# Position-bias indices broadcast once through TensorE, the bias built in two halves, and the zero rows stored right behind the counts

**Profile.** How to read it: one execution, slowest core, us unless ns; L and a number is a source line. 1 busy time by engine, 2 the same in 40 slices (tenths; PEclk the granted TensorE clock), 3 DMA queues, 4 the chain that set the end, 5 groups by cost and what they waited for, 6 DMA issues and landing times.

```text
span 334.4 us, 9567 instructions
## 1 busy us (share of the span) xinstructions
PE 277.8 (83%) x3525; PEld 240.9 (72%) x3525; DVE 245.7 (73%) x529; ACT 192.1 (57%) x418; POOL 158.5 (47%) x211
## 2 busy tenths in 40 slices
PE   0199479989999798889677898939999999999963
PEld 0185357767777676666477797939999999999951
DVE  1444689999999899999744368946898899884552
ACT  1535457777777477777464639504645455454632
POOL 4002287888887779898836658400000000001772
PEclk9999969999999799999678999978999999999995
DMA  7981254424243433333300011222223322310364
GB/s 267 220 184 25 50 161 129 121 84 120 85 119 84 121 99 110 101 100 112 103 27 17 18 54 65 97 83 50 70 73 76 78 74 68 73 40 25 94 166 119
DMA packets 39328, 31.44 MB, mean 94 GB/s; under 512 B 17271, under 2 KB 38202, under 8 KB 39027
## 3 DMA queue, kind: packets, MB, share of 16 engines
q1 hardware_dynamic: 37459, 25.07, 28.4%
q0 software_dynamic: 1536, 3.67, 3.5%
q10 hardware_dynamic: 288, 2.10, 1.6%
HBM read 18.70 MB, written 7.33 MB: 78 GB/s over the span
## 4 chain that ended last, share of the span: by engine, by line
PE 50%; DVE 11%; issue 9%; DMA 9%; POOL 8%; ACT 7%; SPq 3%; POOLq 0%; DVEq 0%; ACTq 0%
PE p_s L1530 8%; PE p_t L1530 7%; PE p_v L1559 6%; PE p_qk L1559 6%; PE p_qk L1032 6%; POOL w1d L1279 4%; DVE sc L862 4%; PE p_v L1047 3%; PE p_x L1116 3%; DMA sorted_tokens<-xhl,slot 2%; PE p_t L1074 2%; DVE kc L841 2%; DMA xhl<-n_L_conv_rel_coords_dram 2%; PE p_n L1108 1%; ACT q L675 1%
## 5 line engine op out<-in xcount | busy, mean ns | idle before, releaser
L1444 DVE TENSOR_TENSOR hp<-hf,hp 128x384 f16<-128x384 f32 x78 | 44.2, 574 | 28.5 <-ACT hf L1323 28.5
L1279 POOL DMA_INDIRECT w1d<-sorted_outputs,row x16 | 15.5, 972 | 99.6 <-DMA sorted_outputs<-yo 95.0
L1320 ACT ACTIVATE hp<-p_t 128x384 f16<-128x384 f32 x38 | 18.7, 492 | 35.8 <-PE p_t L1530 35.8
L1320 ACT ACTIVATE hp<-p_s 128x384 f16<-128x384 f32 x40 | 19.6, 491 | 27.5 <-PE p_s L1530 27.5
L539 POOL TENSOR_SCALAR rstd<-mv 128x1 f32<-128x1 f32 x32 | 7.1, 222 | 47.6 <-DVE mv L831 41.3
L1530 PE MATMUL p_t<-tokT,w1d 128*128 128x128 f16 (+1 forms) x360 | 23.9, 227 | 5.6 <-DMA tokT<-sorted_tokens 5.6
L1032 PE MATMUL p_qk<-xnT,wT 96*128 96x128 f32 x192 | 26.8, 293 | 0.0
L1530 PEld LDWEIGHTS p_t<-tokT,w1d 128*128 128x128 f16 (+1 forms) x360 | 22.6, 102 | 5.8 <-issue 5.8
L1032 PEld LDWEIGHTS p_qk<-xnT,wT 96*128 96x128 f32 x192 | 24.7, 205 | 0.5 <-issue 0.2
L533 POOL TENSOR_TENSOR sc<-sc,mx 128x768 f32<-128x768 f32 x16 | 23.5, 1468 | 0.1
L1431 DVE COPY w1d<-w1s 128x3072 f16 x23 | 21.9, 954 | 0.6 <-issue 0.6
(11 more groups left out here) (212 smaller groups left out, 773.6 us busy)
## 6 DMA issues: line engine op xcount, KB each, us to landing
w2stage<-in_L_ffn_W_dram SPq DMA_DIRECT2D x18, 288.0 KB, 3.3
w1stage<-in_L_ffn_W_dram SPq DMA_DIRECT2D x18, 192.0 KB
w1stage<-in_L_ffn_W_dram SPq DMA_DIRECT2D x36, 96.0 KB
sorted_outputs<-yo SPq DMA_DIRECT2D x23, 96.0 KB, 1.6
xin<-in_x_dram SPq DMA_DIRECT2D x8, 192.0 KB, 4.3
out_dram<-outc SPq DMA_DIRECT2D x8, 192.0 KB, 2.3
sorted_tokens<-void SPq DMA_DIRECT2D x9, 128.0 KB, 1.7
xhl<-n_L_conv_rel_coords_dram ACTq DMA_DIRECT2D x1, 1024.0 KB, 6.2
```

Source lines behind the costliest of these rows:

```text
L1279: pool.indirect_dma_start(out=sel[:, t % GB, :], out_offset=None, in_=ys, in_offset=bass.IndirectOffsetOnAxis(ap=row[:, t:t + 1], axis=0)) ...
L1320: act.activation(hp[:, n % 2, 0, HF * h:HF * h + HF, :], p_h[n % 2][h][:, 0:HF * T].rearrange("p (f t) -> p f t", f=HF), ACT.Gelu, scale=1 ...
L1444: dve.tensor_tensor(hp[:, n % 2, 1, HF * h:HF * h + HF, :], hf[:, n % 2, h, :].rearrange("p (f t) -> p f t", f=HF), hp[:, n % 2, 0, HF * h ...
```

**Starting point.**

| | us |
|---|---|
| median of three runs | 335.38 (334.8 to 336.01) |
| the profiled execution | 336.16 |
| its span, first to last instruction | 334.4 |
| PE busy / DVE / ACT / POOL in the span | 277.8 / 245.7 / 192.1 / 158.5 |
| chain that ended last: PE, DVE, issue, DMA, POOL, ACT | 50%, 11%, 9%, 9%, 8%, 7% |

**Computes.**

```python
x = x + conv(_ln_c(x), ...)
    q, k, v = proj(Wq), proj(Wk), proj(Wv)            # windows of 8 x 8 = 64 positions, 12 heads of 16
    bias = rel_pos_bias[:, rel_coords]                # table (12, 225), indices (64, 64) -> (12, 64, 64)
    attn = einsum(q, k) / SCALE + bias
    o = softmax(attn) @ v ; return o @ Wo_w.T + Wo_b
t = tokens(x); t = t + ffn(_ln_t(t), ...)
    route_prob = softmax(xt @ Ws + bs); p = max; routes = argmax
    h = gelu(einsum("td,edf->tef", xt, W1) + b1)      # 9 experts, 192 -> 768
    out = einsum("tef,efd->ted", h, W2) + b2          # 768 -> 192
    final = where(routes == 0, common, p * sel + (1 - p) * common)
```

**Patch.** It has three parts. First, the indices are loaded once, 64 x 64, and rounded to f16; TensorE broadcasts each of the 64 rows over 113 partitions (`broadcast_indices`: a column of the identity, repeated 113 times, as the stationary operand), 32 rows at a time into `p_s` (read by ACT) and `p_t` (read by DVE). Second, the first two steps are written out by hand on PE, ACT and DVE: `position_bias` comes in two halves, each with two of the four neighbouring matmuls, one ahead of tile 0's projections and one behind them; the weights are transposed in pairs; `small_weights` moves from step 3 to step 2. Two of the weight loads move to ACT's queue. Third, the zero rows of w1 are nine memsets on POOL at step 2 instead of a DMA, and the zero rows behind the sorted tokens are issued by SP ahead of `copy_tail(8)`.

```diff
     def _(sp):
-        stage_1["sync"](sp)
-        stage_2["sync"](sp)
+        pads, tiles = stage_2["sync"](sp)
+        stage_1["sync"](sp, pads)
+        tiles()
...
+            pads()
             sp.wait_ge(w1_hi, 2 * NE)
             copy_tail(NE - 1)
...
-            pool.memset(zeros, 0.0).then_inc(consts0, 1)
...
+            def zero_rows(experts):
+                for e in experts:
+                    pool.memset(w1s[LC:128, e, BIAS, :], 0.0).then_inc(w1_zeroed, 1)
+                pool.wait_ge(w1_zeroed, experts[-1] + 1)
...
+                if step == 2:
+                    pool.wait_ge(rstd1, 2)
+                    zero_rows(range(NE))
...
-            for i in range(2):
-                act.dma_start(idx[i], rel.rearrange("l m -> (l m)")[i * HL * L:(i + 1) * HL * L].unsqueeze(0)
-                              .to_broadcast([128, HL * L])).then_inc(idx_loaded[i], 16)
+            act.dma_start(idx, rel).then_inc(idx_loaded, 16)
+            for m in range(2, 4):
+                act.dma_start(watt[:, m, :, :],
+                              mats[m].rearrange("(r o) c -> o r c", r=2)).then_inc(watt_loaded[m // 2], 16)
...
+                act.wait_ge(idx_mm, 2 * i + 1)
+                act.activation(away[0:TH, i, 0:1024], p_s[0:TH, :], ACT.Identity, bias=minus_row[0:TH, 0:1]
+                               ).then_inc(away_ready, 1)
...
+            def away_from_row(i):
+                dve.wait_ge(consts, 1)
+                dve.wait_ge(idx_mm, 2 * i + 2)
+                for h in range(2):
+                    dve.tensor_scalar(away[0:TH, i, 1024 + 512 * h:1536 + 512 * h], p_t[h][0:TH, :],
+                                      minus_row[0:TH, 0:1], None, ALU.add).then_inc(away_dve, 1)
...
+            def broadcast_indices(i):
+                if i == 1:
+                    pe.wait_ge(away_ready, 1)
+                    pe.wait_ge(away_dve, 2)
+                else:
+                    pe.wait_ge(idx_ready, 1)
+                for h in range(2):
+                    for l in range(16):
+                        row = i * HL + 16 * h + l
+                        bank = p_s[0:TH, l * L:(l + 1) * L] if h == 0 else p_t[l // 8][0:TH, (l % 8) * L:(l % 8 + 1) * L]
+                        mm = pe.matmul(bank, ident16[0:L, row:row + 1].to_broadcast([L, TH]), idx16, start=True,
+                                       stop=True)
+                    mm.then_inc(idx_mm, 1)
...
-                            for j in range(4):
+                            for j in (2 * i, 2 * i + 1):
...
+            broadcast_indices(0)
+            x_to_tokens(0)
+            transpose_table()
+            broadcast_indices(1)
+            transpose_weights(0)
+            normed_to_channels(0)
+            transpose_weights(1)
+            position_bias(0)
+            x_to_tokens(1)
+            project_values(0)
+            project(0)
+            position_bias(1)
+            normed_to_channels(1)
+            for step in range(2, STEPS):
```

More of the change, by code:

```diff
@@ L428, in sync_part @@
             image(0)
[L429 to L433, removed]
+            sp.wait_ge(dve_consts, 1)
             for place, g in enumerate(HEAD_GROUPS):
@@ L747, in late_high @@
                                    ).then_inc(w1_hi, 1)
-            away_from_row()
-            for step in range(STEPS):
-                if step == 1:
-                    keep_weights()
-                    keep_table()
-                if step == 3:
+            away_from_row(0)
+            keep_x(0)
+            keep_table()
+            away_from_row(1)
+            keep_weights(range(0, 2))
+            keep_normedT(0)
+            keep_weights(range(2, 4))
+            keep_x(1)
+            keep_values_0(0)
+            keep_queries(0)
+            keep_bias()
+            keep_normedT(1)
+            for step in range(2, STEPS):
+                if step == 2:
                     small_weights()
@@ L950, in slots @@
                 dve.tensor_copy(slot[:, ts], r16[:, 3, ts]).then_inc(slots_ready, 1)
-            one_hots()
-            for step in range(STEPS):
-                if step == 1:
-                    table_low()
-                    more_constants()
-                    tails()
-                if step == 3:
+            round_indices()
+            away_from_row(0)
+            statistics_1(0)
+            table_low()
+            one_hots(0)
+            normed(0)
+            away_from_row(1)
+            one_hots(1)
+            more_constants()
+            statistics_1(1)
+            keep_values_1(0)
+            head_blocks(0)
+            normed(1)
+            tails()
+            for step in range(2, STEPS):
+                if step == 2:
                     small_weights()
@@ L1310, in sync_part, with pads, tiles @@
-            for i in range(2):
-                sp.wait_ge(out_stored[i], 16 * B // 2)
+            def pads():
+                sp.wait_ge(rpad_ready, 1)
+                for e in range(1, NE):
+                    r = sp.value_load(rpad[0:1, e:e + 1], min_val=0, max_val=LAST_ROW)
+                    sp.dma_start(xs[bass.ds(r, T), :], void[:, :]).then_inc(padded, 16)
+                sp.dma_start(xs[bass.ds(r + T, T), :], void[:, :]).then_inc(padded, 16)
+            def tiles():
+                sp.wait_ge(rtile_ready, 1)
+                sp.wait_ge(padded, 16 * NE)
+                sp.wait_ge(front["scattered"], 16 * NT)
+                for j in range(YB):
+                    load(j)
+                for j in range(NR):
+                    if j + YB < NR:
+                        load(j + YB)
+                    sp.wait_ge(y_kept, routed_at(j) + 1)
+                    sp.dma_start(ys[j * T:(j + 1) * T, :], yo[:, j % YB, :]).then_inc(y_stored[j % YB], 16)
+                for b in range(B):
+                    sp.wait_ge(fin_kept, TPI * (b + 1))
+                    sp.dma_start(out[b].rearrange("(k c) i j -> c k (i j)", k=2), outc[:, b % 2, :, :]
+                                 ).then_inc(out_stored[b % 2], 16)
+                for i in range(2):
+                    sp.wait_ge(out_stored[i], 16 * B // 2)
@@ L1313, in scalar_part @@
+            return pads, tiles
         def scalar_part(act):
```

125 lines of the change are left out of this document (55 added, 70 removed).

**Estimate beforehand.** It took the front's wait chain, bias last, and PE's 5.58 us idleness before the first routed tile as bounds; 7.6 + 4.6 + 2.4 + 1.0 = 15.6 us off 335.38 gave 320, range 316 to 325.

**After the run.** The kernel now needs 4.9% less time.

The changed kernel takes **320.44 us** (median of four runs, 319.76 to 320.73) where the kernel before took 335.69 beside it (334.8 to 337.13). The ratio on record is 0.951, with a 95% interval of 0.946 to 0.957 in which the quotient of the two medians, 0.955, lies too. 320 was forecast, in a range of 316 to 325. The profiled execution took 320.73, its span 319.0 instead of 334.4, so 15.4 us are to be found.

A forecast was written before the change was run, and what follows sets the result against it.

The forecast's parts named there:

- The end: Before the first routed tile: earlier zero-row stores remove PE's 5.58 us gap and 2.1 us of low clock, gain 7.6.
- The bias: Front, PE: last bias matmul done at 23.0 us instead of 27.6, the clock rising behind the first half; gain 4.6.
- The small weights: Front, DVE: `small_weights` moved ahead of the first `add_bias`, mostly into the wait for the bias; gain 2.4 us.
- 0.3 of their 2.7 stay: Front, DVE free 9.1 us behind the bias against 8.8 needed: 0.3 of the small weights' 2.7 us remains.
- The clock: Front, PE goes on 2.7 us earlier at tile 3, so its clock should not fall; 1.0 us counted.
- The sum: Whole kernel: gains of 7.6, 4.6, 2.4 and 1.0 us add to 15.6.
- 1: Front, PE: clock rises earlier, behind the broadcasts; bias done at about 20.5, time 317.5 us; chance 0.18.
- 2: Front, PE: clock stays low through the written-out part; bias done at 27.0, time 324 us; chance 0.12.
- 3: Only one end pays: DVE and POOL bound the front, or stores delay scatters and tail copy; 324 to 328; 0.13 with 5.
- 4: Front, PE: slow 113-column weight loads make the 64 broadcasts costly, 350 ns each giving 341 us; chance 0.05.
- 5: End: PE's gap stays because routed weights or another wait come last; 327.4 us; chance 0.13 together with 3.

The follow-up runs named there:

- e3: Changed kernel with the index broadcast on 128 partitions (128 columns of weights) instead of 113; ratio 0.945 to the kernel before.
- e4: Changed kernel with the bias in one piece behind tile 0's projections, no half ahead of them; ratio 0.956 to the kernel before.
- e9: Changed kernel with DVE's eleven small-weight instructions moved behind the statistics of tile 2; ratio 0.950 to the kernel before.
- e7: Changed kernel with twelve unused f16 matmuls filling PE's wait for tile 2's normed channels; ratio 0.952 to the kernel before.
- e1: Changed kernel with the zero-row stores put back behind the tail copy; ratio 0.976 to the kernel before.
- e6: Changed kernel with POOL's nine memsets done twice; ratio 0.969 to the kernel before.
- e8: Changed kernel with six unused f16 matmuls of 512 columns, on zeros, ahead of the broadcasts; ratio 0.947 to the kernel before.
- e11: Changed kernel with 128-column broadcasts, bias in one piece ahead of the projections, small weights behind tile 2's statistics; ratio 0.951 to the kernel before.
- e12: Changed kernel run again, unedited, beside three later experiments; ratio 0.955 to the kernel before.
- e5: Changed kernel with the small weights back in step 3 on ACT and DVE; ratio 0.958 to the kernel before.
- e2: Kernel before with only the zero-row stores moved ahead of the tail copy; ratio 0.975 to the kernel before.

**Why the prediction was right.**

**The end** was put at 7.6 us and is 8.0, right in each part: the start of the first routed tile comes 25.24 - 19.47 = 5.8 us earlier behind `rpad` (5.58 forecast), and its two layers take 5.52 - 3.28 = 2.2 less (2.1 forecast). Two times on the way were off without effect. The stores took 1.1 us each, not 1.0, and the tail copy went 10.1 us behind `rpad`, not 9.1. The first load, issued at 204.90, landed 2.8 us later, 3.5 before PE's first routed tile; the prediction had 4.7 to spare.

**The bias** was put 4.6 us earlier and is (27.64 to 23.06), with no term of the sum off by more than 0.5 us: 3.2 us for a broadcast (100 ns forecast, 97 measured), the rise of the clock in the first half, 0.88 for `project_values` behind it, 1.9 for the second half. Three slips had no effect: the index load landed 2.9 us behind its issue and not 2.1, still ahead of the constants; PE waited for the second broadcast until 9.27 and not 8.8; and the row of 3.56 us lists 28 bias matmuls where the kernel has 32, which is eight rounds of 0.45 and not seven. That the sum met 23.06 so closely is in part luck. The rise was forecast for the end of the first half and came within it, and in the seven executions with the same instructions ahead the bias is done anywhere from 22.35 to 23.71. e3 shows what the price rested on, the 113 columns, and e4 what the clock rested on. No kernel took the short index load, the two weight loads on ACT's queue, the paired transposes or the removed DMA of zeros apart, so the 4.6 us are the price of these and the new order together.

**The small weights** were put at 2.4 us and are worth 1.9 to 2.1. The step that was mis-sized is "0.3 of their 2.7 stay": 0.7 stay at the first `add_bias` (9.4 us behind the bias and not 8.8). `xn` behind them took 1.06 us beside POOL where e9's took 0.40, which is enough for it, but no kernel shortened `xn` alone.

**The clock** was put at 1.0 us with the words "its clock should not fall". That step failed. PE waits 3.12 us for `xn` and the clock falls all the same (0.72 granted from 30 to 36 us), only some 10 us earlier than before the change. What came is 0.3, the shorter step from the second to the third `add_bias` (6.46 against 6.77). e7 shows that holding the clock up there brings nothing while the low stretch is short. A long one costs: in the eight executions in which tile 3's normed transposes too ran at the low level (0.66 us; e1, e3, e4, e6, e8 to e11) the third `add_bias` stands 14.0 to 15.3 us behind the first, in the three in which they took 0.42 (changed, e12, e7) 13.0 to 13.3. (e5 is left out, as its small weights lie in between.) That the level is the cause agrees with these rows, but no kernel here changed it alone, so it stays open how much of the 1 to 2 us is its own.

**The sum.** Front 4.6 + 2.0 + 0.3 = 6.9 at the third `add_bias` (52.43 - 45.52), where 8.0 was forecast; the attention steps gave 0.4 more by `rpad`; the end 8.0 instead of 7.6. The total came out within 0.5 us because the front's 1.1 too much met 0.8 too little behind it. That is luck in part: 0.4 of the 0.8 is less than two executions of one kernel can differ by in the attention steps.

**The rivals.** 1 is out by e4. 2 did not happen, as the first half brought the rise; e4's 323.9 us are near the 324 of this rival by accident, since its bias is only 1.2 us later and not 4.0. 3, DVE and POOL as the bound of the front, is half true: DVE is the bound from now on, with 0.6 to 0.7 us of price, and e6 shows that POOL would be it with 2 us more. Its other half, stores that hold up the scatters and the tail copy, is out by e2 and by the 3.5 us to spare. 4 is out by the 97 ns, 5 by the missing bracket.

**What to carry to other kernels.**

A store that waits only for an address should stand in its queue where the address is ready, not behind a copy that waits for something slower: the gap it left cost 5.6 us, and the clock that fell in the gap another 2.2. When the last arrival is moved forward, ask at once which engine's own list is next, here DVE's, and what runs beside it on POOL. And count a long wait of PE twice, once for itself and once for the level at which it goes on, but only where PE's work is then on the path: the level cost 2.2 us at the end and nothing that shows in the short stretch of e7.

**What the hardware showed unexpectedly.**

- 128 columns of f16 weights load faster than 113: 53 against 97 ns for a matmul of 64 columns, at the low level of the clock (x's transposes right behind took 0.58 us, and 0.33 later at the high level).
- The clock rises at no fixed place. In executions with the same instructions ahead, the first half of the bias took 2.26 (e1), 2.94, 3.02, 3.05, 3.35, 3.48 and 3.60 us, according to where in it the rise fell. That alone moves the first `add_bias` by 1.3 us.
- The same holds far behind the front. In the changed kernel the steps to the 10th, 11th and 12th `add_bias` are 8.93, 8.73 and 8.66 us, in e12, the same kernel, 8.92, 9.89 and 9.13, with 0.84 granted from 100 to 110 us; before the change they were 8.93, 9.89 and 9.14. At the 16th the two executions of the changed kernel differ by 1.8 us, at `rpad` by 0.2, since the changed kernel's first profile then has 0.50 granted from 160 to 170 us and e12's 0.76. A difference of 1 us between two profiles in the middle of the span is therefore no effect of an edit.
- Two small DVE instructions (L817 and L821 in the changed kernel) of 0.17 us with POOL idle took 0.60 to 1.03 beside POOL's conversions (e9, e11) and 0.62 and 0.70 beside its memsets (e6).
